# Paired self-attention: even probabilities, PSUM copies and scatters shared out anew between ScalarE, VectorE and GpSimd

### Which function is being tuned?

```python
def _rmsnorm(x, gamma):
    return x / jnp.sqrt(jnp.mean(x * x, axis=-1, keepdims=True) + 1e-05) * gamma

def ffn(x, theta, ...):                       # the part the change touches
    xn = _rmsnorm(x, gamma1)                  # x is (8, 256, 128)
    q, k, v = heads(xn @ q_w + q_b), heads(xn @ k_w + k_b), heads(xn @ v_w + v_b)   # 16 heads of 64
    q, k = _rope(q, theta), _rope(k, theta)
    scores = einsum('bhqd,bhkd->bhqk', q, k) / sqrt(64)
    attn = softmax(where(causal, scores, -inf))
    ctx = einsum('bhqk,bhkd->bhqd', attn, v).reshape(b, s, 1024)
    attn_out = ctx @ o_w + o_b + xn
    an = _rmsnorm(attn_out, gamma2)
    shared = gelu(an @ sh_w1 + sh_b1) @ sh_w2 + sh_b2
    aff = softmax(an @ router_w + router_b)   # 31 experts
    topv, topi = top_k(aff, 3)
    gates = sum(one_hot(topi, 31) * topv[..., None], axis=-2)
    h = gelu(einsum('bsd,edh->besh', an, re_w1) + re_b1)
    routed = einsum('bse,besh,ehd->bsd', gates, h, re_w2) + einsum('bse,ed->bsd', gates, re_b2)
    return shared + routed + an + attn_out

x = layernorm(x + linear_attention_blocks(x))         # 4 blocks, 512 tokens a group
x = layernorm(x + cross_attention(x, ctx_1024, mask)) # 16 heads of 8
x = layernorm(x + ffn(x))
```

### Which lines change?

Before, the even probabilities were normalised by GpSimd in the pairs 0 to 19 and by ScalarE in the pairs 20 to 31. Now GpSimd does them in all pairs but 22 to 27, and there VectorE does, right behind its own reciprocal. In the last steps (28 to 32) VectorE instead of ScalarE copies the two transposed odd tiles out of PSUM. ScalarE copies the transposed even tile ahead of its exponentials in some steps (n = 5 and 6, and n = 7 from g = 2). The scatters are placed anew: the table now has two counts for each step, one ahead of GpSimd's odd normalisation and one behind it. The pieces "choose", "rank" and "base" of the last but one group move up to n = 5 and to other places within the step, with the next scores issued ahead of "base" there. The cast of the chosen experts' numbers to float (`topf`) falls away, and the comparison reads the integers.

```diff
--- before.py
+++ after.py
@@ -194,7 +194,7 @@
         gT = shared([E + 1, GT])
         top = shared([128, NT, 8])
         topi = shared([128, NT, 8], mybir.dt.uint32)
-        topf = shared([128, NT, 8])
+        shared([128, NT, 8])
         Vc = shared([128, 2, TPG, 4 * HD], at=35 * 1024 + 512)
         cw = shared([128, HT, GT], at=0)
         lg = shared([128, NT, E])
@@ -352,7 +352,7 @@
         s_xd = sem("spare_bank_filled")
         s_xu = sem("spare_bank_read")
         c_pn = sem("self_probs_normalised")
-        c_pe = sem("self_even_probs_normalised_by_scalar_engine")
+        c_pe = sem("self_even_probs_normalised_by_vector_engine")
         s_qr = [sem(f"halves_placed{i}") for i in range(2)]
         c_s = sem("self_scores_done")
         c_nm = sem("self_max_ready")
@@ -459,32 +459,46 @@
         PAIRS = SU * NG // 2
         PPG = SU // 2
         FINISH = ("turn", "logits", "gates", "b2")
-        EVEN_ON_ACT = 5 * PPG // 2
+        EVEN_ON_VECTOR = range(22, 28)
+        LAST_PAIRS = range(28, PAIRS + 1)
+
+        def pool_normalised(u):
+            return u + 1 - len([G for G in EVEN_ON_VECTOR if 2 * G <= u])
+
+        def copied_by_vector(G, r):
+            return G in LAST_PAIRS
+
+        def copy_first(G):
+            g, n = divmod(G, PPG)
+            return 1 <= g < NG and (n in (5, 6) or n == 7 and g >= 2)
+
         EARLY_PIECE = {3: "turn", 7: "pick"}
         NEXT_PIECE = {6: "base"}
+        NEXT_LAST = {5: "rank"}
+        BASE_LAST = {5: "base"}
         MID_PIECE = {3: "logits", 6: "gates", 7: "b2"}
         LATE_PIECE = {5: "rank"}
         TAIL_AT = {0: "tokens0", 1: "tokens1", 2: "context", 3: "out", 6: "rms"}
 
-        def piece_of(table, G):
+        def piece_of(table, G, last=False):
 
             g, n = divmod(G, PPG)
             if not 1 <= g < NG or n not in table:
                 return []
             piece, fg = table[n], g - 1
-            if piece == "pick" and fg != NG - 2 or piece in ("rank", "base") and fg == 0:
+            if piece == "pick" and fg != NG - 2 or piece in ("rank", "base") and (fg == 0 or (fg == NG - 2) != last):
                 return []
             return [(piece, fg)]
 
         def early_pieces(G):
-            return piece_of(EARLY_PIECE, G)
+            return ([("tail", TAIL_AT[0], B - 1)] if G == 0 else []) + piece_of(EARLY_PIECE, G)
 
         def next_pieces(G):
-            return piece_of(NEXT_PIECE, G)
+            return piece_of(NEXT_PIECE, G) + piece_of(NEXT_LAST, G, True) + piece_of(BASE_LAST, G, True)
 
         def mid_pieces(G):
             g, n = divmod(G, PPG)
-            tail = [("tail", TAIL_AT[n], B - 1)] if g == 0 and n in TAIL_AT else []
+            tail = [("tail", TAIL_AT[n], B - 1)] if g == 0 and n and n in TAIL_AT else []
             outs = [("out", 1, g - 1)] if 1 <= g < NG and n == 1 else []
             return tail + outs + piece_of(MID_PIECE, G)
 
@@ -515,7 +529,7 @@
         COMBINE_AFTER = {DENSE_K + 8: 0, DENSE_K + 11: 1, DENSE_K + 14: 2, DENSE_K + 17: 3, DENSE_K + 20: 4, DENSE_K + 23: 5,
                          DENSE_K + 26: 6, DENSE_K + 28: 7, DENSE_K + 29: 8}
         STATS_AFTER = {DENSE_K + 15: 0, DENSE_K + 24: 1, DENSE_K + 30: 2}
-        SCATTER_AT = {22: 3, 23: 3, 24: 3, 25: 3, 26: 2, 27: 2, 28: 4, 29: 4, 30: 6, 31: 6}
+        SCATTER_AT = {22: (0, 3), 23: (3, 0), 24: (3, 0), 25: (3, 0), 26: (3, 0), 27: (3, 0), 28: (3, 1), 29: (2, 2), 30: (3, 2), 31: (3, 2)}
         EARLY_BATCHES = -(-(3 * SA + E) // 4)
         GATHER_FROM = SLOT_K + EARLY_BATCHES + 1
         NORMS = (0, 1, 2, 3)
@@ -535,10 +549,11 @@
         LAST_DONE = {what: i + 1 for i, what in enumerate(LAST_ORDER)}
         GATHERED = [(m_sc, 16 * 3 * ST)] + [(g_y[i], 0) for i in range(8)]
 
-        def scatters(G):
-
-            done = sum(n for at, n in SCATTER_AT.items() if at < G)
-            return range(done, done + SCATTER_AT.get(G, 0))
+        def scatters(G, second):
+
+            done = sum(sum(n) for at, n in SCATTER_AT.items() if at < G)
+            first, then = SCATTER_AT.get(G, (0, 0))
+            return range(done + first, done + first + then) if second else range(done, done + first)
 
         def expert_numbers_of(engine, first, count):
 
@@ -973,7 +988,7 @@
 
             def pair_step(G):
                 g, n = divmod(G, PPG)
-                if G < EVEN_ON_ACT:
+                if G < PAIRS and G not in EVEN_ON_VECTOR:
                     normalised_probs(2 * G)
                 if n == 2 and 1 <= g < NG:
                     finish("root", g - 1)
@@ -985,14 +1000,12 @@
                     cross_root(B - 1)
                 if G == 5:
                     cross_rms(B - 1)
-                if G < 30:
-                    for i in scatters(G):
-                        scatter(i)
+                for i in scatters(G, False):
+                    scatter(i)
                 if G < PAIRS:
                     normalised_probs(2 * G + 1)
-                if G >= 30:
-                    for i in scatters(G):
-                        scatter(i)
+                for i in scatters(G, True):
+                    scatter(i)
                 for step in halves_of(G)[1:]:
                     pool.wait_ge(s_xu, spare_count(step) + 1)
                     rotate(step[1] // 4, step[1] // 2 % 2)
@@ -1297,40 +1310,37 @@
                     last = act.activation(xnr[:, n, :], ao[:, n, :], ACT.Copy, scale=rms[:, 1, n:n + 1])
                 last.then_inc(s_xnr, 1)
 
+            def even_copied(G):
+                act.wait_ge(c_t, 3 * (G - 1) + 1)
+                if G >= 2:
+                    act.wait_ge(c_pv, G - 1)
+                act.activation(PTc[:, 0, 0, :], bank[4], ACT.Copy).then_inc(c_pt[0], 1)
+
             def pair_step(G):
                 g, n = divmod(G, PPG)
+                if copy_first(G):
+                    even_copied(G)
                 if G < PAIRS:
                     exps(2 * G, (0, 1))
+                if G >= 1 and not copy_first(G):
+                    even_copied(G)
+                if G >= 2:
+                    keep(G - 2)
                 if n == 4 and 1 <= g < NG:
                     finish("router", g - 1, None)
-                if G >= 1:
-                    act.wait_ge(c_t, 3 * (G - 1) + 1)
-                    if G >= 2:
-                        act.wait_ge(c_pv, G - 1)
-                    act.activation(PTc[:, 0, 0, :], bank[4], ACT.Copy).then_inc(c_pt[0], 1)
-                if G >= 2:
-                    keep(G - 2)
-                for piece, fg in early_pieces(G):
-                    if piece == "turn":
-                        finish(piece, fg, spare_place((piece, fg)))
+                for step in early_pieces(G):
+                    if step[0] == "turn":
+                        finish(step[0], step[1], spare_place(step))
                 if n == 2 and 1 <= g < NG:
                     finish("squares", g - 1, None)
                 if G < PAIRS:
                     exps(2 * G + 1, (1, 0))
                 if G >= 1:
-                    for i, r in enumerate((0, 1)):
-                        act.wait_ge(c_t, 3 * (G - 1) + 2 + i)
+                    for r in [r for r in range(2) if not copied_by_vector(G, r)]:
+                        act.wait_ge(c_t, 3 * (G - 1) + 2 + r)
                         act.activation(PTc[:, 1, r, :], bank[5 - r], ACT.Copy).then_inc(c_pt[1 - r], 1)
                 for fg in scale_step(G):
                     scaled(fg)
-                if EVEN_ON_ACT <= G < PAIRS:
-                    act.wait_ge(c_ri, 2 * G + 1)
-                    for r in range(2):
-                        for mm in range(2):
-                            c = 2 * r + mm
-                            last = act.activation(Pc[:, 2 * G % 4, r, mm, 0:128], Pc[:, 2 * G % 4, r, mm, 0:128], ACT.Copy,
-                                                  scale=rinv[:, 2 * G % 4, c:c + 1])
-                    last.then_inc(c_pe, 1)
                 for step in mid_pieces(G):
                     if step[0] == "gates":
                         finish(step[0], step[1], spare_place(step))
@@ -1759,14 +1769,12 @@
                     dve.wait_ge(m_st, n0 + 7)
                     for i in range(g * TPG, (g + 1) * TPG):
                         last = nc.vector.max_index(topi[:, i, :], top[:, i, :], lg[:, i, :])
-                    last.then_inc(m_st, 1)
-                    dve.wait_ge(m_st, n0 + 8)
-                    nc.vector.tensor_copy(topf[:, tiles, :], topi[:, tiles, :]).then_inc(m_st, 1)
+                    last.then_inc(m_st, 2)
                 if piece == "choose":
                     dve.wait_ge(m_st, n0 + 9)
                     for j in range(3):
                         last = nc.vector.tensor_tensor(oneh[:, j, tiles, :], expf[:, :].unsqueeze(1).to_broadcast([128, TPG, E]),
-                                                       topf[:, tiles, j:j + 1].to_broadcast([128, TPG, E]), ALU.is_equal)
```

(75 more changed lines are left out.)

### What did one profiled run look like?

How to read it: one execution, slowest core, us unless ns; L and a number is a source line. 1 busy time by engine, 2 the same in 40 slices (tenths; PEclk the granted TensorE clock), 3 DMA queues, 4 the chain that set the end, 5 groups by cost and what they waited for, 6 DMA issues and landing times.

```text
span 864.1 us, 17234 instructions
## 1 busy us (share of the span) xinstructions
PE 774.5 (90%) x5325; PEld 531.0 (61%) x5325; DVE 652.4 (75%) x2377; ACT 602.7 (70%) x1521; POOL 544.4 (63%) x618
## 2 busy tenths in 40 slices
PE   5799999999879999999879999899889876989993
PEld 2344444444456677676557687687658655978763
DVE  3788888889798998889868867876876651565686
ACT  3588788777489999998647758667776965354343
POOL 4888888888663333332467878667587857544562
PEclk9899999999999999999999999999999997999997
DMA  8300000000015111100232222222222253354111
GB/s 241 118 2 0 1 1 0 1 0 1 1 40 157 40 37 48 36 1 2 50 74 60 71 69 50 62 72 49 66 68 75 56 162 113 123 183 126 41 49 55
DMA packets 57851, 51.88 MB, mean 60 GB/s; under 512 B 11586, under 2 KB 43042, under 8 KB 57762
## 3 DMA queue, kind: packets, MB, share of 16 engines
q1 hardware_dynamic: 55394, 46.05, 19.3%
q0 software_dynamic: 2304, 4.72, 1.9%
q10 hardware_dynamic: 64, 0.02, 0.0%
HBM read 21.66 MB, written 12.32 MB: 39 GB/s over the span
## 4 chain that ended last, share of the span: by engine, by line
PE 51%; POOL 18%; DVE 13%; issue 9%; ACT 7%; another core or an unknown queue 1%; ACTq 0%; DVEq 0%; POOLq 0%
PE psum L2115 5%; PE psum L2282 5%; DVE area L1526 4%; PE psum L2143 4%; PE psum L2132 4%; PE psum L2344 3%; PE psum L2165 3%; POOL area L972 3%; POOL area L886 3%; PE psum L2493 3%; PE psum L2422 3%; PE psum L2442 2%; PE psum L1999 2%; POOL area L883 2%; POOL rT L751 2%
## 5 line engine op out<-in xcount | busy, mean ns | idle before, releaser
L1289 ACT ACTIVATE area<-area,negmax 128x128 f32<-128x128 f32 (+1 forms) x256 | 113.0, 446 | 65.3 <-DVE negmax L1526 61.1
L972 POOL TENSOR_TENSOR area<-area,rinv 128x1024 f32<-128x1024 f32 (+1 forms) x52 | 81.5, 1568 | 63.8 <-DVE rinv L1838 62.9
L1137 ACT ACTIVATE area<-area,negmax 128x256 f32<-128x256 f32 x256 | 108.8, 505 | 0.0
L1526 DVE CUSTOM_DVE_ANT_0 area<-psum,area 128x256 f32<-128x256 f32 x256 | 93.2, 420 | 17.1 <-PE psum L2100 16.3
L1512 DVE SCALAR_TENSOR_TENSOR area<-psum,ccol,cs 128x1024 f32<-128x1024 f32 x64 | 82.0, 1281 | 17.7 <-PE psum L2143 17.2
L1526 DVE CUSTOM_DVE_ANT_0 area<-psum,maskc 128x128 f32<-128x128 f32 (+1 forms) x256 | 73.7, 353 | 19.5 <-PE psum L2165 16.3
L2115 PE MATMUL psum<-ident,area 128*128 128x128 f32 x512 | 69.8, 276 | 8.8 <-DVE area L1568 7.3
L2143 PE MATMUL psum<-area,qkw 128*128 128x512 f32 x128 | 67.3, 608 | 6.9 <-DVE area L1512 5.4
L2115 PEld LDWEIGHTS psum<-ident,area 128*128 128x128 f32 x512 | 55.9, 140 | 18.1 <-issue 10.7
L2282 PE MATMUL psum<-area 128*128 128x512 f32 x128 | 63.6, 600 | 1.0
L777 POOL TENSOR_TENSOR ve<-mv,eps_o 128x2 f32<-128x2 f32 x8 | 1.6, 197 | 92.6 <-DVE mv L1494 92.6
(11 more groups left out here) (315 smaller groups left out, 2096.0 us busy)
## 6 DMA issues: line engine op xcount, KB each, us to landing
area<-area SPq DMA_DIRECT2D x256, 64.0 KB
slot_out<-area SPq DMA_DIRECT2D x17, 256.0 KB
area<-slot_in SPq DMA_DIRECT2D x8, 512.0 KB, 3.8
slot_in<-gate SPq DMA_DIRECT2D x5, 768.0 KB, 4.6
area<-in_L_ffn_re_w SPq DMA_DIRECT2D x14, 256.0 KB
area<-in_mask_BxSxS_ik SPq DMA_DIRECT2D x8, 256.0 KB, 3.3
area<-in_L_attn_W SPq DMA_DIRECT2D x5, 256.0 KB, 6.4
area<-in_x SPq DMA_DIRECT2D x4, 256.0 KB, 3.4
```

What stands on the lines that cost most here:

```text
L972: pool.tensor_tensor(p4, p4, rinv[:, u % 4, 0:4].unsqueeze(2).to_broadcast([128, 4, w]), ALU.mult).then_inc(c_pn, 1)
L1137: last = act.activation(P[:, n % 4, r, mm, :], P[:, n % 4, r, mm, :], ACT.Exp, bias=negmax[:, n % 4, r, mm:mm + 1], scale=-1.0)
L1289: last = act.activation(Pc[:, u % 4, r, mm, 0:w], Pc[:, u % 4, r, mm, 0:w], ACT.Exp, bias=negmax[:, u % 4, r, mm:mm + 1], scale=-1.0, accu ...
L1526: return nc.vector.tensor_tensor_reduce(out=dst, in0=scores, in1=mask, scale=scale, scalar=HIGHEST, op0=ALU.add, op1=ALU.min, accum_out=low)
```

### How long did it take before?

| what | value |
|---|---|
| time, median of 3 runs | 869.92 us (867.57 to 871.04) |
| the profiled execution's own time, and its span | 865.94 us, 864.1 us |
| busy: PE, PEld, DVE, ACT, POOL | 774.5, 531.0, 652.4, 602.7, 544.4 us |
| chain that ended last, share of the span | PE 51%, POOL 18%, DVE 13%, issue 9%, ACT 7% |
| mean granted TensorE clock | 0.979 |
| 680 to 715 us: PE, DVE, ACT, POOL busy of 35 us | 26.73, 20.73, 26.74, 24.95 us |
| 715 to 735 us: PE, DVE, ACT, POOL busy of 20 us; clock | 13.22, 1.29, 10.18, 13.91 us; 0.74 |

### What was predicted before the run?

No engine was full; from pair 22 GpSimd's in-order queue was taken to set the steps. Gains of 2 us at pair 22, 1 us behind the last normalisation and 0.5 us for copies made 3 to 3.5 us less: 866.7 us (861.0 to 872.5).

### Faster or slower?

New time over old: 1.0088, so slower.

The changed kernel takes 875.24 us (median of 27 runs, 869.39 to 881.43), beside 867.57 us (863.05 to 871.28) for the kernel before in as many runs: ratio 1.0088, with an interval of 1.0067 to 1.011. It is slower by 0.9%, about 7.7 us. The profiled execution took 871.88 us, span 870.1 us, so its trace shows a milder case than the median: the two traces differ by 6.0 us.

A forecast was written before the change was run, and what follows sets the result against it.

The forecast's parts named there:

- Relief of ScalarE is mostly off the path: ScalarE loses four even normalisations of 0.40 us in each of twelve pairs; most of this was claimed to lie off the path.
- Two microseconds gained at pair 22: At pair 22 GpSimd no longer waits 2.8 us for slot numbers before three scatters and the odd normalisation; 2 us gained.
- The fuller GpSimd queue fills its idle time and moves nothing: From pair 26 to the last odd normalisation, 9.3 us of added GpSimd work fits 9.4 us idle; its start hardly moves.
- One and a half microseconds back at the end: Behind the last normalisation, two scatters left instead of six gain 1 us; copies shared by two engines gain 0.5 us.
- The stall of 4.9 us stays in its place: ScalarE's 4.9 us wait for something unnamed was expected to stay.
- The other side: Fuller GpSimd queue sets steps 26 to 31, stall on top: 4 to 5 us more, about 874.5 us; slower by over 0.5%: 0.13.

### Why was the prediction wrong?

The forecast was 866.7 us (861.0 to 872.5), a gain of 3 us on the median of 869.92 us known then. Measured were 875.24 us beside 867.57 us, a ratio of 1.0088.

**The main cause was a term that the sum did not have.** The change lets ScalarE copy the transposed even probabilities out of PSUM ahead of its exponentials in eight pair steps. The prediction named neither this reordering nor a price for it; it treated ScalarE as an engine that was only relieved. With the copy put back behind the exponentials, and all the rest as in the changed kernel, it took 867.68 us, ratio 0.9982 (0.9961 to 1.0002). With the early copy alone put into the kernel before, it took 874.90 us, ratio 1.0076 (1.0044 to 1.0108). So this reordering is enough to make the loss, and without it the loss is gone.

ScalarE works in order, so a copy whose input is not there holds back exponentials whose input is. In pair step 22 they start 2.66 us after the first row minimum that VectorE made for them, instead of 0.52 us; over all 32 steps ScalarE's idle time ahead of its even copies is 48.6 us, beside 18.8 us in the kernel before and 15.9 us with the copy put back. The Trainium skill, "Trainium Architecture — The Big Picture", section "Inside one NeuronCore", says that each engine has its own instruction stream and meets the others only through semaphores. The trace agrees: in step 22 ScalarE stood still until 623.78 us for TensorE's transposes, 3.65 us in all, while VectorE's first minimum for the next instructions was there from 621.87 us.

The exponentials feed VectorE's even reciprocal. Behind this stand, on VectorE, the slot numbers of a group of tokens and the odd reciprocal, and for that GpSimd's odd normalisation waits. The gap between the odd normalisations of pairs 21 and 22 is 12.34 us with the early copy and 10.49 us without. Of these 1.85 us, 0.95 us come where TensorE works at half the clock with the early copy (granted 0.50) and at the full one without (1.00): its value projection takes 2.07 us instead of 1.13 us.

The place of the loss is not the same in both kernels. With the early copy alone 6.7 us of it lie between pairs 28 and 31, where ScalarE's wait for the last but one even copy, 4.91 us in the kernel before, became one of 9.16 us and had the exponentials behind it instead of ahead. In the changed kernel the early copy adds 0.6 us there, and of the 4.5 us that it adds up to pair 31 in the traces 3.7 us have come up by pair 24. There two other parts of the change take a share as well: undone alone, with the early copy left in, three scatters of step 22 gave back 0.6% and the packed pieces of step 29 perhaps 0.4%.

**Relief of ScalarE is mostly off the path: held.** The prediction gave nothing for the even normalisations that ScalarE lost. ScalarE's busy time fell from 602.7 to 583.7 us, and all of the change without the early copy is at 0.9982 (0.9961 to 1.0002), no gain clear of noise. No run takes this relief alone.

**Two microseconds gained at pair 22: wrong in sign.** The prediction took GpSimd's wait of 2.8 us for the slot numbers as removed, since three scatters moved from ahead of the odd normalisation of pair 22 to behind it. The odd normalisation has to wait for VectorE's reciprocal, which is made behind the very piece that makes the slot numbers: GpSimd sat idle 7.99 us until 634.11 us, and the three scatters then stood in front of pair 23 together with its own three. From pair 21 to 23 the kernel before takes 19.05 us, the changed one 24.41 us, and the one with the early copy put back still 22.94 us. With the scatters of this step put back ahead of the normalisation the kernel took 869.88 us, ratio 1.0023 (0.9993 to 1.0054), beside 1.0088.

**The fuller GpSimd queue fills its idle time and moves nothing: wrong.** The prediction set 9.3 us of new work on GpSimd against 9.4 us of its idle time ahead of pairs 30 and 31. From the odd normalisation of pair 25 to that of pair 31 the kernel before takes 60.6 us, the changed one 68.2 us, and the one with the copy put back 67.6 us. That idle time did go, but the new work cost time elsewhere. In the steps to pairs 26 and 27 GpSimd had no idle time ahead of the odd normalisation, and one scatter more in each made them 1.26 and 1.27 us longer. And a new wait of 7.25 us for a reciprocal opened in step 29, where three pieces (the choice of the experts, their ranking, and the slot numbers) are now packed ahead of it. That packing alone, in the kernel before, gave 868.91 us, ratio 1.0004 (0.998 to 1.0028): it widens the gap from pair 28 to 29 from 7.49 to 14.00 us and narrows the next two by 3.5 us together. Undone alone in the changed kernel it gave 872.82 us, ratio 1.0047 (1.0021 to 1.0073), but there the stretch from pair 25 to 31 took 70.7 us in the trace, so the packing is not what makes it long. What does, beside the two scatters, was not separated.

**One and a half microseconds back at the end: mis-sized.** The prediction counted 1 us for the scatters that no longer stand behind the last odd normalisation and 0.5 us for copies shared by two engines. From the last odd normalisation to the end the span has 136.3 us after and 140.9 us before, 4.6 us less. With the early copy put back, 3.7 us less here and a lead of 4.9 us at pair 21 stand against 11.0 us lost between, 2.4 us in all between the two traces, while the measured ratio is 0.9982. The lead at pair 21 was not in the sum either, and which part of the change makes it was not run. So the rest of the change came near to the 0.9963 that the forecast amounts to, but by other and larger terms that cancel: luck, as far as the sum goes.

**The stall of 4.9 us stays in its place: did not hold in this trace.** In the kernel before ScalarE waited 4.91 us, with no named releaser, for the last but one even copy. That wait is gone from there, and one of 5.32 us stands 18 us earlier. What ends these waits is open.

**The other side.** The prediction priced a slower outcome at about 874.5 us, close to what came, but by GpSimd's queue. The kernel that has that queue and no early copy is not slower, so the number was met for another reason, by luck.

What stays open: the traces show 4.5 us between the changed kernel and the one with the copy put back at pair 31 (733.85 and 729.31 us), while the medians differ by 7.6 us, and the ratios by 1.06%, which is 9.2 us. The profiled execution of the changed kernel is one of its faster ones, so a part of the loss lies in executions of which there is no trace. Waits that open and close between executions, as told below, are a likely place for it, but this was not shown.

### What carries over to other kernels?

In an in-order engine an instruction whose input may be late holds back a ready one behind it: here one such copy, in eight of 32 steps, cost 0.8%. Before a copy is moved up, compare in the timeline when its input comes with when the input of the next one comes. A diff is priced move by move, also the moves that look like pure order, and each is looked for in the idle column ahead of its instruction. Where one gap between two steps doubles, look at the next two gaps and at the tail before it is called the loss: what makes the widest gap here cost nothing clear of noise by itself. Where an engine comes to its work without idle time, as GpSimd in two steps here, an instruction more costs its full length, and idle time in a later step does not pay for it. Parts undone one by one (the packed pieces, the three scatters, the early copy) gave 4, 6 and 11 thousandths where the whole loss is 9, so the parts do not add.

### What did the runs show of the hardware that was not expected?

TensorE's mean granted clock over the span is 0.979 in the kernel before and 0.963 after. Stretches from 680 to 760 us, with the busy times of TensorE, its loads, VectorE, ScalarE and GpSimd, then the granted clock, in the kernel before and after:

```profile
680.00:720.00 40.00, 27.14 (x265) 21.40 (x264) 20.93 (x114) 26.84 (x98) 28.78 (x25) 0.94 0.49 144
720.00:760.00 40.00, 36.76 (x295) 33.42 (x295) 14.94 (x36) 20.06 (x57) 24.06 (x45) 0.89 0.35 110
```

```profile
680.00:720.00 40.00, 29.11 (x223) 23.01 (x221) 23.02 (x101) 17.16 (x63) 28.56 (x25) 0.79 0.35 100
720.00:760.00 40.00, 32.89 (x287) 28.98 (x288) 17.77 (x55) 16.15 (x52) 26.54 (x39) 0.96 0.37 115
```

A granted clock of 0.79 is a mix of both levels, 1.2 and 2.4 GHz. The early copy is not the source of it in this stretch: in the changed kernel with the copy put back, which is not slower than the kernel before, the same first stretch has 0.75. What a fall costs is seen in the sixteen score matmuls of one pair, 1.58 us in the changed kernel with the copy put back (617 to 619 us, granted 1.00) and 2.93 us in the changed kernel (643 to 645 us, granted 0.50):

```profile
617.24 1.58 PE L2194 MATMUL psum<-area 64*128 64x128 f32 x16
```

```profile
643.69 2.93 PE L2194 MATMUL psum<-area 64*128 64x128 f32 x16
```

In the changed kernel with the early copy kept up to step 23 only, TensorE waited 4.12 us for VectorE, the stretch behind it was granted 0.50, and the scores took 2.93 us:

```profile
643.75 1.65 PE L2172 MATMUL psum<-area,qkw 128*128 128x512 f32 x2 [4.12 <-DVE area L1522]
...
647.33 2.93 PE L2194 MATMUL psum<-area 64*128 64x128 f32 x16
```

```profile
645.00:650.00 5.00, 5.00 (x25) 4.24 (x24) 2.06 (x3) 0.00 (x0) 3.98 (x4) 0.50 0.36 95
```

The Trainium skill, "TensorE: Matmul & The Clock Gate", section "HAM oscillation — how this bites in real kernels", tells of a kernel whose waits between bursts, there for DMAs, send TensorE back to the half clock. This trace agrees, with a wait for VectorE. In the changed kernel itself the clock fell at the same place behind a shorter wait, 1.75 us.

The same code does not always keep the same step. The changed kernel and the one with the early copy kept up to step 23 have the same code up to step 28, yet the gap from pair 23 to 24 is 8.78 us in the one trace and 13.14 us in the other, which also holds a wait of VectorE with no named releaser:

```profile
656.07 1.28 DVE L1522 SCALAR_TENSOR_TENSOR area<-psum,ccol,cs 128x1024 f32<-128x1024 f32 x1 [2.49 <-remote]
```

The kernel with the scatters of step 22 put back has such a gap too (13.03 us), and its times fall into two heaps some 7 us apart. What opens this wait in one execution and not in another was not found, nor whether it is what parts the two heaps.
